# First attention of a decoder kernel: scores as pairs of 32-row tiles, attention products in pairs, a new order, and preparation moved to the first steps

## What was changed

- Queries and keys: the keys are widened once per sequence, by head within a group (`kmask` 128 x 4 instead of 128 x 16), to 128 x 480. A group's scores are a product over the 32 rows that hold its heads; groups 0 and 1 are issued together, and then groups 2 and 3, each pair on two row tiles and in two banks.
- Columns of Wv and rows of Wo are permuted on the host to fit; the mask of the values is made on the chip.
- The products of probabilities and values come two groups at a time (8 products in a row); there are four buffers of transposed probabilities instead of two.
- A step spans one more phase (output and residual of sequence s-3), and the first steps begin at -3. Copies of the normalized input, queries, values, attention output and two of four transposed probabilities are on VectorE (before: one of four, the others on ScalarE).
- Ternary weights, quantized matrix and position products are computed in steps -1 to 4; their loads are issued in the first steps (two on ScalarE's queue). Some of the ternary arithmetic is on GpSimd.
- The last steps of the first attention alternate with the first steps of the feed-forward.

```diff
-LOOPS = ((4, NB - 4), (4, NB - 4), (8, NB - 4))
+EARLY = 5
+LOOPS = ((6, 12), (4, NB - 4), (8, NB - 4))
...
-            peeled(attn0, -2, LOOPS[0][0])
+            peeled(attn0, -3, LOOPS[0][0])
             looped(attn0, LOOPS[0])
             peeled(attn0, LOOPS[0][1], NB + 1)
-            peeled(ffn0, -3, -1)
-            peeled(attn0, NB + 1, NB + 2)
-            peeled(ffn0, -1, LOOPS[1][0])
+            for s in range(3):
+                peeled(ffn0, s - 3, s - 2)
+                peeled(attn0, NB + 1 + s, NB + 2 + s)
+            peeled(ffn0, 0, LOOPS[1][0])
...
+                if at_step(s, -3):
+                    sp.dma_start(x_all[:, first:early, :], x[first:early].rearrange("b s d -> s b d")).then_inc(x_early, 16)
+                if at_step(s, -2):
+                    for dst, src in ((rhsT_sb, rhsT), (posT_sb, posT)):
+                        sp.dma_start(dst[:, :], src).then_inc(ffn_loaded if dst is rhsT_sb else r_loaded, 16)
+                    sp.dma_start(wr1_sb[:, :], wr1).then_inc(r_loaded, 16)
+                    sp.dma_start(x_all[:, early:NB, :], x[early:NB].rearrange("b s d -> s b d")).then_inc(x_loaded, 16)
...
+                for k, w, change in ((0, wup_sb, hsq[:, :]), (1, wdn_sb, relw[0][:, 512:512 + DFF])):
+                    if at_step(s, 3 + k):
+                        pool.wait_ge(setup_v, 17 + 2 * k)
+                        link(pool.tensor_tensor(change, change, w[:, :], ALU.subtract))
+                    if at_step(s, 4 + k):
+                        link(pool.tensor_tensor(w[:, :], w[:, :], change, ALU.add))
...
-                    dve.tensor_tensor(heads(cols(kexp[p], g, HG * SK), HG),
-                                      PS[:, 6, S:S + SK].unsqueeze(1).to_broadcast([D, HG, SK]),
-                                      kmask_sb[:, g * HG:(g + 1) * HG].unsqueeze(2).to_broadcast([D, HG, SK]),
-                                      ALU.mult).then_inc(A0["kexp"], 1)
...
+                    dve.tensor_tensor(heads(kexp[p], HG), PS[:, 4, S:S + SK].unsqueeze(1).to_broadcast([D, HG, SK]),
+                                      kmask_sb[:, :].unsqueeze(2).to_broadcast([D, HG, SK]), ALU.mult).then_inc(A0["kexp"], 1)
...
-                    mm(PS[:, g, 0:HG * SK], ident_bf[:, :], causal_sb[:, :], stop=False)
-                    mm(PS[:, g, 0:HG * SK], qT[p][:, :], cols(kexp[p], g, HG * SK), start=False)\
-                        .then_inc(A0["scores"], 1)
...
+                    pe.wait_ge(A0["kexp"], t + 1)
+                    for g, bank in ((0, 0), (1, 1)):
+                        rows = slice(32 * g, 32 * g + 32)
+                        last = mm(PS[:, bank, 0:HG * SK], qT[p][rows, :], kexp[p][rows, :], start=False)
+                    last.then_inc(A0["scores0"], 1)
...
+                    pe.wait_ge(A0["probT0"], t + 1)
+                    pe.wait_ge(A0["probT1"], t + 1)
+                    for g in (0, 1):
+                        for q in range(HG):
+                            last = mm(PS[32 * q:32 * q + 32, 6, 0:S], vexp[p][:, g * D + 32 * q:g * D + 32 * q + 32],
+                                      probT0[g][:, q * S:(q + 1) * S], start=(g == 0), stop=(g == G - 1))
+                    last.then_inc(A0["av0"], 1)
```

More of the change, by code:

```diff
@@ L69, in decoder_kernel @@
         relw = ring("relw", [S, H * WIN])
-        kexp = [r[:, 0:H * SK] for r in relw]
+        kexp = [r[:, 0:HG * SK] for r in relw]
         relr = ring("relr", [S, H * SK])
+        probT0 = probT + [r[0:SK, 0:HG * S] for r in relr]
         kT = ring("kT", [D, NPAIR * SK])
@@ L184, in _ @@
         def _(sp):
-            first = 2
+            first, early = 2, EARLY
             sp.dma_start(ident_sb[:, :], ident).then_inc(first_loaded, 16)
@@ new lines, in _, with link, scale_probs @@
+            pool.wait_ge(vmask_set, 1)
+            for g in range(G):
+                strip = vmask_sb[:, g * D:(g + 1) * D].rearrange("p (q k i) -> p q k i", q=HG, k=G)[:, :, g, :]
+                pool.memset(strip, 1.0).then_inc(vmask_set, 1)
+            pool.wait_ge(vmask_set, 1 + G)
+            sg = [0]
+            def link(ins):
+                sg[0] += 1
+                ins.then_inc(setup_g, 1)
+                pool.wait_ge(setup_g, sg[0])
+            def attn0(s, par):
+                def scale_probs(p, g):
+                    pr = heads(cols(prob[p], g, HG * SK), HG)
+                    return pool.tensor_tensor(pr, pr, cols(rsum[p], g, HG).unsqueeze(2).to_broadcast([S, HG, SK]), ALU.mult)
+                t, p = s - 2, par
+                if on(t):
+                    pool.wait_ge(A0["rsum"], 4 * t + 4)
+                    scale_probs(p, 3).then_inc(A0["scaled"], 1)
+                t, p = s - 1, 1 - par
+                if on(t):
+                    pool.wait_ge(A0["rsum"], 4 * t + 1)
+                    scale_probs(p, 1).then_inc(A0["scaled"], 1)
+                    pool.wait_ge(A0["rsum"], 4 * t + 2)
+                    scale_probs(p, 0).then_inc(A0["scaled"], 1)
+                    pool.wait_ge(A0["rsum"], 4 * t + 3)
+                    scale_probs(p, 2).then_inc(A0["scaled"], 1)
+                t, p = s + 3, 1 - par
+                if on(t):
@@ L282, in attn0 @@
                     pool.wait_ge(A0["var"], t + 1)
-                    after(pool, A0["xn"], t - 1)
                     pool.tensor_tensor(rstd[p][:, 0:1], ve[p][:, 0:1], mhalf[:, :], ALU.pow).then_inc(A0["rstd"], 1)
[L285 to L298, removed]
+                t, p = s, par
@@ L380, in probT_evac @@
[L380 to L386, removed]
+            for dst, src in ((kmask_sb, kmask), (causal_sb, causal)):
                 act.dma_start(dst[:, :], src).then_inc(attn0_loaded, 16)
+            for dst, src in ((wup_sb, wupT), (wdn_sb, wdnT)):
+                act.dma_start(dst[:, :], src).then_inc(ffn_loaded, 16)
@@ L388, in _ @@
             act.wait_ge(consts, 5)
             load_table(ACT.Exp)
-            act.wait_ge(attn0_loaded, 16 * 7)
             def attn0(s, par):
[L393 to L427, removed]
@@ new lines, in exp_heads @@
+                def exp_heads(scores, p, g, first):
+                    for q in range(first, first + 2):
+                        n = g * HG + q
+                        last = act.activation(cols(prob[p], n, SK), cols(scores, q, SK), ACT.Exp, bias=nmax[p][:, n:n + 1],
+                                              accum_out=ssum[p][:, n:n + 1])
+                    return last
+                t, p = s - 2, par
+                if on(t):
+                    act.wait_ge(A0["probT_ps"], 4 * t + 1)
+                    act.activation(probT0[2][:, :], PS[0:SK, 5, :], ACT.Copy).then_inc(A0["probT2"], 1)
@@ new lines, in attn0 @@
+                t, p = s - 1, 1 - par
+                if on(t):
+                    act.wait_ge(A0["nmax"], 4 * t + 3)
+                    exp_heads(PS[:, 2, :], p, 2, 0)
+                if at_step(s, 1):
+                    act.wait_ge(r_ps, 4)
+                    act.activation(rT[:, 6:8, :], heads(PS[:, 6, 0:2 * NPOS], 2), ACT.Copy).then_inc(r_set, 1)
+                t, p = s - 1, 1 - par
+                if on(t):
+                    act.wait_ge(A0["nmax"], 4 * t + 4)
+                    exp_heads(PS[:, 3, :], p, 3, 0)
@@ new lines, in attn0 @@
+                t, p = s, par
+                if on(t):
+                    act.wait_ge(A0["nmax"], 4 * t + 1)
+                    exp_heads(PS[:, 1, :], p, 1, 0)
+                    act.wait_ge(A0["nmax"], 4 * t + 2)
+                    exp_heads(PS[:, 0, :], p, 0, 0)
+                if at_step(s, 0):
+                    act.wait_ge(r_ps, 2)
+                    act.activation(rT[:, 2:4, :], heads(PS[:, 6, 0:2 * NPOS], 2), ACT.Copy).then_inc(r_set, 1)
+                t, p = s, par
+                if on(t):
+                    exp_heads(PS[:, 1, :], p, 1, 2).then_inc(A0["probs"], 1)
+                    exp_heads(PS[:, 0, :], p, 0, 2).then_inc(A0["probs"], 1)
@@ L606, in link, with ternary @@
                 dve.wait_ge(setup_v, sv[0])
[L608 to L612, removed]
+            def ternary(k, w, change):
+                link(dve.tensor_scalar(change, w[:, :], tiny[k][:, 2:3], None, ALU.is_lt))
+                link(dve.scalar_tensor_tensor(out=change, in0=w[:, :], scalar=tiny[k][:, 1:2], in1=change,
@@ L613, in ternary, with attn0 @@
                                               op0=ALU.is_gt, op1=ALU.subtract))
-                link(dve.tensor_tensor(hsq[:, :], hsq[:, :], w[:, :], ALU.subtract))
-                link(dve.tensor_tensor(w[:, :], w[:, :], hsq[:, :], ALU.add))
-            def prepare_weights(s):
-                if at_step(s, NB - 4):
+            def attn0(s, par):
+                t, p = s - 1, 1 - par
+                if on(t):
+                    dve.wait_ge(A0["scores1"], t + 1)
+                    dve.tensor_reduce(out=cols(nmax[p], 2, HG), in_=heads(PS[:, 2, 0:HG * SK], HG),
```

(195 more changed lines are left out.)

257 lines of the change are left out of this document (70 added, 187 removed).

## The computation

```python
x = x + L0_xattn(layernorm(x), ctx, ctx)   # per head: softmax(causal(q k^T * 8**-0.5)) v, then Wo; ctx is 120 x 128
x = x + L0_ffn(layernorm(x))               # weights made ternary: sign(w) * (|w| > 0.5 * mean|w|), gelu between
x = x + L1_xattn(layernorm(x), ctx, ctx)   # 16 heads of 64, relative positions: head_r = pos_emb @ Wr
x = x + L1_ffn(layernorm(x))               # int8 product with rhs, scaled by the absolute maximum
```

## The kernel as it stood

| | before |
|---|---|
| median of 3 runs | 513.72 us (513.66 to 1153.17) |
| profiled execution: time, span | 513.01 us, 511.2 us |
| TensorE (PE) busy | 470.5 us, 92% |
| VectorE (DVE) busy | 420.2 us, 82% |
| ScalarE (ACT) busy | 403.7 us, 79% |
| GpSimd (POOL) busy | 250.3 us, 49% |
| granted TensorE clock, mean | 0.989 |

### Its profile

One profiled execution on the slowest core, in us unless ns is written; L12 is line 12 of the kernel. 1 busy time (PEld: TensorE's weight loads), 2 busy tenths in 40 slices (PEclk: granted clock), 3 DMA queues, 4 the chain that ended last, 5 costly groups with the idle time before them and its releaser, 6 DMA issues.

```text
span 511.2 us, 14096 instructions
## 1 busy us (share of the span) xinstructions
PE 470.5 (92%) x4583; PEld 344.9 (67%) x4583; DVE 420.2 (82%) x1288; ACT 403.7 (79%) x1547; POOL 250.3 (49%) x345
## 2 busy tenths in 40 slices
PE   3899999999997899999999999999999999999971
PEld 1556565565655577877788877777877877887760
DVE  3768878788976798659897999899899988988984
ACT  1888988889886455659989888988988888898961
POOL 1656556556562665202344354445445444534574
PEclk9999999999999899999999999999999999999996
DMA  5160000000000000388885567459547645848200
GB/s 153 60 230 12 7 5 9 5 10 6 5 4 2 1 0 1 74 208 205 183 192 131 132 161 177 117 124 204 122 114 180 157 118 143 195 117 202 47 6 21
DMA packets 53463, 49.06 MB, mean 96 GB/s; under 512 B 42913, under 2 KB 48289, under 8 KB 53409
## 3 DMA queue, kind: packets, MB, share of 16 engines
q1 hardware_dynamic: 52976, 47.97, 38.5%
q10 hardware_dynamic: 432, 0.39, 0.3%
HBM read 23.19 MB, written 25.17 MB: 95 GB/s over the span
## 4 chain that ended last, share of the span: by engine, by line
PE 76%; DVE 11%; ACT 4%; issue 3%; SPq 2%; DMA 2%; POOL 2%; DVEq 0%; POOLq 0%; ACTq 0%
PE PS L930 64%; PE PS L942 5%; PE PS L1061 5%; ACT prob L375 2%; DVE nmax L673 1%; PE PS L1047 1%; DVE probT L703 1%; DMA relr<-rel_scratch 1%; SPq L227 1%; SPq L219 1%; ACT fin L540 1%; PE PS L956 1%; DVE xf L784 1%; DMA x_all<-in_x 1%; DVE uo L847 1%
## 5 line engine op out<-in xcount | busy, mean ns | idle before, releaser
L316 POOL TENSOR_TENSOR prob<-prob,rsum 128x480 f32<-128x480 f32 x64 | 65.1, 1017 | 120.6 <-DVE rsum L778 46.5
L456 ACT ACTIVATE prob<-prob,nmax 128x120 f32<-128x120 f32 x256 | 98.3, 392 | 0.9 <-DVE nmax L859 0.6
L375 ACT ACTIVATE prob<-PS,nmax 128x120 f32<-128x120 f32 x256 | 90.1, 387 | 10.2 <-DVE nmax L673 9.2
L276 POOL TENSOR_TENSOR prob<-prob,rsum 128x480 f32<-128x480 f32 x64 | 63.3, 989 | 39.9 <-DVE rsum L660 39.5
L930 PE MATMUL PS<-relw,qT 128*128 128x480 f32 x128 | 62.9, 573 | 0.0
L375 ACT ACTIVATION_READ_ACCUMULATOR prob<-PS,nmax 128x1 f32 x256 | 59.9, 234 | 0.0
L930 PE MATMUL PS<-rT,qv 64*64 64x184 f32 x1024 | 52.6, 327 | 5.9 <-ACT fin L540 5.9
L456 ACT ACTIVATION_READ_ACCUMULATOR prob<-prob,nmax 128x1 f32 x256 | 50.8, 198 | 0.0
L942 PEld LDWEIGHTS PS<-ident,prob 128*120 128x120 f32 x256 | 30.6, 137 | 22.4 <-issue 18.5
L930 PEld LDWEIGHTS PS<-xnT,wq 128*128 128x128 f32 x288 | 37.2, 193 | 12.4 <-issue 8.4
L930 PE MATMUL PS<-xnT,wq 128*128 128x128 f32 x288 | 42.3, 285 | 2.7 <-ACT xnT L400 1.6
(11 more groups left out here) (177 smaller groups left out, 1150.2 us busy)
## 6 DMA issues: line engine op xcount, KB each, us to landing
rel_scratch<-relw SPq DMA_DIRECT2D x64, 368.0 KB, 4.3
relr<-rel_scratch SPq DMA_DIRECT2D x64, 240.0 KB, 5.4
ctx<-in_ctxT SPq DMA_DIRECT2D x32, 60.0 KB, 1.8
out_x<-fin SPq DMA_DIRECT2D x16, 64.0 KB, 1.6
x_all<-in_x SPq DMA_DIRECT2D x1, 896.0 KB, 5.3
wr<-in_wr SPq DMA_DIRECT2D x1, 512.0 KB, 4.3
wq<-in_wq SPq DMA_DIRECT2D x1, 512.0 KB, 5.5
wk<-in_wk SPq DMA_DIRECT2D x1, 512.0 KB, 6.3
```

What stands on the lines that cost most here:

```text
L276: pool.tensor_tensor(pr, pr, rsum[p][:, g * HG:(g + 1) * HG].unsqueeze(2).to_broadcast([S, HG, SK]), ALU.mult).then_inc(sems["scaled"], 1)
L316: return pool.tensor_tensor(pr, pr, cols(rsum[p], g, HG).unsqueeze(2).to_broadcast([S, HG, SK]), ALU.mult)
L375: last = act.activation(cols(prob[p], n, SK), src(q), ACT.Exp, bias=bias[p][:, n:n + 1], accum_out=ssum[p][:, n:n + 1])
L456: last = act.activation(cols(pr, n, SK), cols(pr, n, SK), ACT.Exp, bias=bias[:, n:n + 1], accum_out=total[:, n:n + 1])
```

## Expected

The prediction took TensorE to bound the first attention's step. Sixteen shorter steps gain 22 us, the end gains 5 us and the start costs about 7 us: 20 us less, 494 us, range 483 to 507.

## On the chip

Change in run time: -4.7%.

The changed kernel takes 489.63 us (median of 4 runs, 489.1 to 490.66) against 513.69 us before: ratio 0.9528, 95% interval 0.9503 to 0.9552, 24.1 us less. The span of the profiled execution falls from 511.2 to 487.7 us, by 23.5 us; its mean granted clock is 0.989 in both.

The account below looks back on a forecast made before the run.

Parts of the forecast that it names:

- The mechanism: First attention, bounded by TensorE: score products on two overlapping row tiles and fewer waits shorten the step to about 7.9 us.
- The gain in the scores: First attention's score products: fully overlapping tile pairs need 1.6 instead of 3.2 us a step; 0.8 to 1.6 us counted.
- a long row of tiles: Second attention, cited as evidence that small tiles overlap: 1024 products of 327 ns on 64x64 tiles fit into 52.6 us.
- The waits: TensorE in the first attention: about 0.4 us of waits for VectorE's maxima and copy should go with the deeper order.
- the 1.4 that I used: First attention: forecast saving per step in us, taking the step to about 7.9 us.
- The step and its count: First attention: step falls to about 7.9 us, 1.4 us saved in each of sixteen steps.
- my 22 us: First attention: forecast total saving, 1.4 us a step times 16 steps.
- stay near 7.2 us a step: VectorE in the first attention: loses three widenings, 1.9 us, and gains five copies, 1.8 us by estimate.
- The start: First steps: preparation and position products moved there, with their earlier weight loads, cost about 7 us.
- The end: End of the first attention: preparation and position products gone and feed-forward interleaved with the tail gain 5 us.

## Afterwards

### Why the prediction was right

The forecast was 494 us, in a range of 483 to 507, with faster by over 2% the likeliest outcome; the kernel takes 489.6 us. The mechanism was right; that the sum came so close is in part luck, since its terms were off in both directions.

**The main cause.** Two score products on different row tiles (each fills 32 of the 128 rows) run at the same time. A pair holds TensorE for 1.00 us where two full-height products took 1.62 us, and TensorE bounds the step. With the row tiles taken back, every score product over all 128 rows in the otherwise unchanged new kernel, the time is 501.6 us: the tiles carry 12.0 of the 24.1 us. It is the overlap and not the smaller height: with both products of a pair on the same 32 rows a pair takes 1.80 us, the step 8.79 and not 7.20 us, and the kernel 513.1 us, as long as before (its first six steps got slower too, for a reason that was not tested).

The other half of the gain belongs to the order, the buffers and the moves together. In the traces of the kernel before and of the new kernel with full-height scores, nine steady steps give 7.5 us of it (82.29 to 74.82) and the end 5.5 (28.84 to 23.33), and the start takes 2.3 back. These parts were not tried one by one.

The Trainium skill, TensorE: Matmul & The Clock Gate, section "Why this matters for your kernels", says that a product of 32 rows takes as long as one of 128 rows and that what is gained is the tiles' running at once; the trace agrees in that the smaller height saves nothing: a pair on the same rows takes 1.80 us, against 1.61 to 1.71 at full height.

**The gain in the scores.** I priced it at 0.8 to 1.6 us a step and counted on a lone pair's overlapping less than a long row of tiles. Right: four products at 0.81 us became two pairs at 1.00 us, 1.24 us less; with every score product at full height the two pairs take 3.32 us and not 2.00, and the step 8.31 us, so the net is 8.31 - 7.20 = 1.11 us: some 0.20 us of the 1.32 goes back, since the transposes around the tiles are that much longer. The Trainium skill, TensorE: Matmul & The Clock Gate, section "Part 3: Packing small matmuls", would have a pair last as long as one product and some 4 ns more, by estimate about 0.81 us here; the trace has 1.00 us, and the measurement decides.

**The waits.** I counted 0.4 us a step for waits that the deeper order takes away. TensorE's idle share in the steady part was (56 - 53.88) / 56 between 70 and 126 us, 0.35 us a step, and is zero now. But the step without the tiles' effect fell by 9.14 - 8.31 = 0.83 us. What I left out is the value products in pairs: eight in a row take 0.58 us, two fours 0.72 us, which is 0.28 us a step. The transposes of the probabilities make about 0.19 more: in the step of the kernel before that starts at 73.98 us they hold TensorE for 0.44 us and three times 0.53, 2.03 us, and for 1.84 us in the new kernel with full-height scores. I counted neither. My own terms (0.8 to 1.6 and 0.4) have their middle at 1.6 us and not at the 1.4 that I used.

**The step and its count: errors that offset each other.** The step was forecast at 7.9 us and is 7.20, 1.94 us less than before and not 1.4. I multiplied by sixteen, but only the nine steps from sequence 7 to 16 have the whole gain, 17.4 us. The six steps before them run no faster than before (49.46 against 48.67 us); with the ternary arithmetic of the weights left out of the new kernel they take 42.51 us, so they gain 6.2 us that this arithmetic takes away again. Against my 22 us stand 17.4 and 6.2: a gain per step put too low and a count put too high.

**VectorE.** I expected it to stay near 7.2 us a step, three widenings less against five copies more. It was 7.5 us (45.89 of 56 us, of 9.14) and is 6.3 us (12.26 of 14 us, of 7.20). The four small copies cost 0.26 to 0.29 us by their records and the larger one 0.66, the three widenings that went 0.64 us each, so these do nearly cancel. About 0.8 us come from an instruction that I hadn't counted, the normalization of a coming sequence, which stands at another place in the list now (kernel before, then changed kernel):

```profile
80.11 1.16 DVE L595 TENSOR_SCALAR xn<-x_all,mv,rstd 128x128 f32 x1
...
76.83 0.32 DVE L664 TENSOR_SCALAR xn<-x_all,mv,rstd 128x128 f32 x1
```

Why it took so long before, no run here shows. VectorE never came to bound the steady step.

**The start.** I took 7 us for all of the preparation in the first steps. Leaving the ternary arithmetic alone out of the changed kernel takes it to 482.96 us, 6.7 us less, all of it between the first and the seventh sequence. TensorE waited up to 1.97 us for a copy that stood behind the arithmetic in VectorE's list, and then ran for some microseconds at a lower clock (0.75 between 48 and 52 us), which the kernel without the arithmetic does not show. The rest of the preparation was not measured by itself; without the ternary arithmetic those six steps last 7.09 us on the average, no longer than a steady one. Against the kernel before the loss up to the seventh sequence is 1.4 us, since the shorter steps pay for most of the arithmetic.

**The end.** I added 5 us; it is 7.4 us from the last sequence's projections to the first up product (28.84 to 21.44). Cutting ternary arithmetic and position products from the kernel before gains 4.2 us, 3.8 of it in this stretch (28.84 to 25.02), so these, which left the end, are by this measure the larger part; the tiles in the last steps are 1.9 us (23.33 with full height against 21.44). What the alternating of the last attention steps with the feed-forward is worth was not tried by itself.

**Was the move of the preparation right?** These numbers speak against it: at the end it cost the old kernel 4.2 us (with the ternary arithmetic left out and the position products cut from 3.6 to some 0.8 us by estimate, it took 509.5 us), and the ternary arithmetic alone costs the new one 6.7 us at the start. But what the position products cost in the first steps was not measured, and a kernel of the new order with the preparation at its end was not tried, so this stays open.

**What the chain did not tell.** The chain of waits of the kernel before shows 3.1 us of ternary arithmetic and 3.6 us of position products near the end. With the ternary arithmetic alone left out the kernel takes 513.68 us (ratio 0.9997, interval 0.9984 to 1.0009), with short position products alone 513.1 us (0.9973, 0.9955 to 0.9991), with both 509.54 us. In the traces each cut alone brings the first product of the feed-forward 1.6 us earlier, and both together 4.2 us, so they hid 1.0 us from each other. In these executions more than that went with the clock: before and with both cuts one window of 4 us at the start of the feed-forward has a granted clock near half (0.58 and 0.60), with the first cut alone two (0.59, 0.56), with the second alone three (0.57, 0.50, 0.65).

### What to carry to other kernels

A product that filled only 32 rows cost what a full one did (1.80 us a pair against 1.61 to 1.71); what paid was a partner on other rows, issued right beside it (1.00 us). In this kernel the partner also wrote into another bank; one bank for both was not tried. Work put into the first steps of a pipeline is not free because the pipeline is filling: in an in-order list a few long instructions ahead of one small copy can hold up the engines that need it, here by 1.97 us, so look at what stands behind them. A line in the chain of waits is a candidate and no price: take out what runs beside it too, and look at the clock behind it, before you believe either.

### What was not expected of the hardware

- Two products of 32 rows on the same rows, one after the other, are slower than two of 128 rows: 1.80 us a pair against 1.61 to 1.71, and the transposes behind them take 0.20 us more a step. The Trainium skill, TensorEngine Tiling (Array Packing), section "Key Properties", says that a change of the tiling mode drains TensorE. The longer transposes next to the tiles fit this, but no run here shows a drain by itself, nor why the products themselves are longer.
- TensorE's clock fell after a short gap: it waited for 1.97 us until 44.82 us, having been busy for 4.03 of the 6 us from 42 to 48, and the granted clock was 0.88 of 2.4 GHz in that window and 0.75 from 48 to 52 us, so part of both was spent at 1.2 GHz. In the kernel before without the ternary arithmetic, TensorE came to the feed-forward 1.6 us earlier and lost 1 us of it at a clock of 0.59 and 0.56 in two windows of 4 us. With short position products alone it also came 1.6 us earlier and was below 0.7 in three such windows, and the stage's last up product came 1.0 us later than before. An earlier start of a sparse stretch was not an earlier end.
